# Hadamard transform of the gate and up weights: the first add and subtract over row blocks as GpSimd instructions in seven of eight groups

### Which function is being tuned?

```python
def _L0_ffn_ref(input, SU_ug, SU_dp, Wscale_ug, Wscale_dp, W_up, W_gate, W_down):
    n = SU_ug.shape[0]                       # 512
    x = input.reshape(-1, n)
    x = fwht(x * SU_ug) / SCALE              # Walsh-Hadamard over 512 columns
    x_up = x @ W_up.T * (Wscale_ug[:INTER] * SCALE)
    x_gate = x @ W_gate.T * (Wscale_ug[INTER:] * SCALE)
    x = jax.nn.silu(x_gate) * x_up
    x = fwht(x * SU_dp) / SCALE
    x = x @ W_down.T * (Wscale_dp * SCALE)
...
x = x + _L0_attn_ref(_layernorm(x, axis=-1), ...)
x = x + _L0_ffn_ref(_layernorm(x, axis=-1), ...)
x = x + _L1_attn_ref(_layernorm(x, axis=-1), ...)
x = x + _L1_ffn_ref(_layernorm(x, axis=-1), ...)
```

### Which lines change?

For every "u" group but the first, GpSimd makes the sum and the difference of the row blocks 0 and 2 and of 1 and 3 (`pair_sums`, two instructions of 128x1024 elements each) into a new tile `paired`. TensorE then needs two matmuls in place of four for each row block of the result. The next raw group is loaded once the sums are made. The instructions of the plain splits stay where they are.

```diff
+                paired = sb(prep_only, "paired", [P, 2, 2, 512])
...
+            u_at = [i for i, kind in enumerate(kinds) if kind == "u"]
+            pairs_at = {prep_places[4 * i - 2 + 2 * part]: (i, part) for i in u_at[1:] for part in range(2)}
...
                             g = group_of[i] + (2 if kinds[i] == "u" else 1)
-                            if m == 3 and g < kinds.count(kinds[i]):
-                                sp.wait_ge(S_pmm, 4 * i + 4)
+                            if m == (1 if kinds[i] == "u" and group_of[i] else 3) and g < kinds.count(kinds[i]):
+                                if kinds[i] == "u" and group_of[i]:
+                                    sp.wait_ge(S_pd, 2 * group_of[i])
+                                else:
+                                    sp.wait_ge(S_pmm, 4 * i + 4)
                                 load_raw(kinds[i], g)
...
                         if kinds[i] == "u":
-                            pe.wait_ge(S_raw[g % 2], 16 * (g // 2 + 1))
+                            if g == 0:
+                                pe.wait_ge(S_raw[0], 16)
+                            else:
+                                pe.wait_ge(S_pd, 2 * (g - 1) + m // 2 + 1)
                         else:
                             pe.wait_ge(S_bf, 4 * g + 4)
                         wait(pe, S_pl, 4 * (i - 1) + m + 1)
+                        if kinds[i] == "u" and g:
+                            for k in range(2):
+                                last = nc.tensor.matmul(PF[m][:, :], had[:, k * (m % 2), :], paired[:, m // 2, k, :],
+                                                        start=(k == 0), stop=(k == 1))
+                            last.then_inc(S_pmm, 1)
+                            return
...
+                    def pair_sums(i, part):
+
+                        g = group_of[i]
+                        pool.wait_ge(S_raw[g % 2], 16 * (g // 2 + 1))
+                        if g > 1:
+                            pool.wait_ge(S_pmm, 4 * u_at[g - 1] + 2 * part + 2)
+                        nc.gpsimd.tensor_tensor(paired[:, part, :, :], raw_u[:, g % 2, 0:2, :], raw_u[:, g % 2, 2:4, :],
+                                                ALU.subtract if part else ALU.add).then_inc(S_pd, 1)
...
+                                if state_at(c, n, m) in pairs_at:
+                                    pair_sums(*pairs_at[state_at(c, n, m)])
```

More of the change, by code:

```diff
@@ L211, in build @@
             S_wsc = sem("raw_scaled"); S_pmm = sem("prep_mm"); S_ph = sem("prep_hi"); S_pl = sem("prep_lo")
-            S_bf = sem("butterfly"); S_sel = sem("selectors")
+            S_bf = sem("butterfly"); S_pd = sem("pairs_summed"); S_sel = sem("selectors")
             S_su = [sem(f"up_stored{i}") for i in range(4)]; S_sd = [sem(f"down_stored{i}") for i in range(2)]
```

### What did one profiled run look like?

How to read it: one execution, slowest core, us unless ns; L and a number is a source line. 1 busy time by engine, 2 the same in 40 slices (tenths; PEclk the granted TensorE clock), 3 DMA queues, 4 the chain that set the end, 5 groups by cost and what they waited for, 6 DMA issues and landing times. The chain is left out here.

```text
span 1732.4 us, 19079 instructions
## 1 busy us (share of the span) xinstructions
PE 1503.9 (87%) x5792; PEld 1032.0 (60%) x5792; DVE 1062.3 (61%) x1591; ACT 586.8 (34%) x1034; POOL 794.1 (46%) x491
## 2 busy tenths in 40 slices
PE   6989966899948899988999899999992799999992
PEld 3344323577736677766887787778772455555551
DVE  4887688787898887889988755452453122222220
ACT  4444633344534335343423322121210122222220
POOL 3467853353644445634554325662276222222222
PEclk9999988999969999999999999999995899999996
DMA  6899663356644666657555568997760699999986
GB/s 203 255 279 279 195 221 130 97 160 196 202 142 149 200 218 219 218 170 245 189 183 167 150 200 275 374 322 233 233 204 25 184 314 312 323 321 322 322 227 126
DMA packets 193541, 380.41 MB, mean 220 GB/s; under 512 B 20994, under 2 KB 95106, under 8 KB 192944
## 3 DMA queue, kind: packets, MB, share of 16 engines
q1 hardware_dynamic: 164784, 321.71, 58.2%
q0 software_dynamic: 20032, 39.92, 9.7%
q10 hardware_dynamic: 8640, 17.73, 2.9%
HBM read 301.65 MB, written 124.35 MB: 246 GB/s over the span
## 5 line engine op out<-in xcount | busy, mean ns | idle before, releaser
L1450 POOL TENSOR_TENSOR y<-y,hc 128x2048 f32<-128x2048 f32 x64 | 293.2, 4581 | 249.0 <-DVE hc L1292 249.0
L588 PE MATMUL bank<-tokT,ring 128*128 128x512 f32 x768 | 307.3, 400 | 12.8 <-DVE xall L1147 6.9
L1274 DVE TENSOR_TENSOR_SCAN bx<-bank,state,bx 128x512 f32<-128x512 f32 x256 | 312.7, 1267 | 0.8
L590 PE MATMUL bank<-tokT,ring 128*128 128x512 f32 x768 | 302.0, 393 | 0.0
L589 PE MATMUL bank<-tokT,ring 128*128 128x512 f32 x768 | 301.7, 393 | 0.0
L938 ACT ACTIVATE bank<-dl,an 128x512 f32<-128x512 f32 x256 | 171.0, 684 | 329.6 <-DVE bx L1274 329.5
L1456 POOL TENSOR_TENSOR act<-th,act 128x512 fp32r<-128x512 f32 x96 | 126.3, 1315 | 269.0 <-ACT act L862 268.7
L817 PE MATMUL bank<-wgu,xeT 128*128 128x384 f32 x512 | 177.7, 490 | 0.0
L588 PEld LDWEIGHTS bank<-tokT,ring 128*128 128x128 f32 x768 | 145.7, 190 | 49.0 <-issue 17.4
L600 PE MATMUL bank<-ring,act 128*128 128x512 f32 x360 | 147.6, 410 | 22.7 <-DVE th L1136 17.4
L590 PEld LDWEIGHTS bank<-tokT,ring 128*128 128x128 f32 x768 | 145.6, 190 | 32.0
(11 more groups left out here) (147 smaller groups left out, 2032.3 us busy)
## 6 DMA issues: line engine op xcount, KB each, us to landing
ring<-w_all SPq DMA_DIRECT2D x288, 512.0 KB, 3.7
wgu<-wgu_in SPq DMA_DIRECT2D x64, 768.0 KB, 7.6
wde<-wd_in SPq DMA_DIRECT2D x64, 384.0 KB, 6.1
slots<-empty_in SPq DMA_DIRECT2D x16, 1154.0 KB, 8.2
xe<-slots ACTq DMA_DIRECT2D x60, 288.5 KB, 7.1
w_all<-staged_u SPq DMA_DIRECT2D x64, 256.0 KB, 3.2
w_all<-fst SPq DMA_DIRECT2D x48, 256.0 KB, 3.7
w_all<-staged_d SPq DMA_DIRECT2D x32, 256.0 KB, 4.0
```

The lines of the kernel that those rows point to most:

```text
L588: nc.tensor.matmul(b[:, :], w[:, k, 0, :], x[:, 0, k, :], start=(k == 0), stop=False)
L590: last = nc.tensor.matmul(b[:, :], w[:, k, 1, :], x[:, 0, k, :], start=False, stop=(k == KT - 1))
L1274: nc.vector.tensor_tensor_scan(bx[:, k, :], dA[k % 2][:, :], bx[:, k, :], state[:, k, n:n + 1], ALU.mult, ALU.add).then_inc(S_sc, 1)
L1450: nc.gpsimd.tensor_tensor(y[c % 2][:, :, :], y[c % 2][:, :, :], hc[:, :, :], ALU.add).then_inc(S_ya, 1)
```

### How long did it take before?

| | before |
|---|---|
| median of 3 runs | 1742.09 us (1740.38 to 1750.31) |
| profiled execution, its own time | 1734.25 us |
| its span in the profile | 1732.4 us |
| TensorE busy | 1503.9 us (87%) |
| VectorE busy | 1062.3 us (61%) |
| GpSimd busy | 794.1 us (46%) |
| ScalarE busy | 586.8 us (34%) |
| mean granted clock of TensorE | 0.945 of full speed |

### Did it help?

New time over old: 1.0067, so slower.

The kernel after takes 1757.62 us (median of 7 runs, 1753.24 to 1765.77). Seven runs of the kernel before, the three known ahead and four more, have a median of 1745.01 us. The ratio is 1.0067, with a 95% interval of 1.0045 to 1.0089: slower, by some 12 us.

The account below looks back on a forecast made before the run. TensorE was taken to set the first chunk's pace, with GpSimd becoming the limit after the change. A 5 us gain less a 2 us loss gave net 3 us, 1742 to 1739 us, range 1726 to 1753 us.

Parts of the forecast that it names:

- TensorE set the pace of the first chunk: First chunk, 57 to about 210 us: TensorE busy throughout three stretches while VectorE has idle time in each.
- The sums: GpSimd, first chunk: 14 new sums of 128x1024, each like the butterfly of that shape at 2354 ns, add 33 us.
- the matmuls that go: TensorE, gate and up groups: 112 of 256 records go, about 50 us, most of which can't be cashed.
- The two states behind 178 us: GpSimd additions from 178.33 to 217.14 us: two new sums make about 41 us of 38.8, a loss of 2 us.
- The eight states ahead of them: First chunk, ahead of 178 us: states without a butterfly fall to about 13 us, others by tenths; gain 5 us.
- The strongest way to the other side: First chunk: butterflies queue behind sums, TensorE waits, its clock falls; 12 us later, 1754 us; slower by over 0.5%: 0.20.
- the DMA share: First chunk: at 0.83 to 0.99, it leaves the eight earlier states a gain of less than 10 us.

### Why was the prediction wrong?

The prediction was 1739 us, 3 us faster, from 1726 to 1753 us; the kernel after took 1757.62 us, 0.67% slower than before (1.0045 to 1.0089). The main cause: the new GpSimd sums stand ahead of the additions to y and of the last butterfly pair of each down group in GpSimd's queue. In the trace of the first chunk this cost 4.3 us at state 4, where the late addition held up a small VectorE instruction, and 5.9 and 6.0 us at states 7 and 10, where TensorE waited 7.79 and 7.71 us for the late butterfly and VectorE 8.71 and 8.56 us for TensorE; less 2.7 us won elsewhere, that is 13.5 us. With the sums cut to next to no time the kernel took 1740.6 us (ratio 0.9989), and with all sums at full length, the last butterflies put ahead of the additions and one tiny VectorE instruction moved to ScalarE it took 1742.11 us (0.9991). So the 33 us of new work can be had for nothing; what costs is where it stands, and what waits behind it.

- The prediction had TensorE set the pace of the first chunk from 57 to about 210 us. This failed. It was read from TensorE's busy time, 16.00 of 16 us in two stretches and 15.00 of 15 in a third. Up to state 3 the kernel after, with matmuls gone, keeps the pace of the kernel before to 0.1 us, and only states 5, 6 and 9 gained, 2.7 us in all. In the kernel before the product at a state's end waited for TensorE at states 5, 6, 7 and 10 only, for 0.78, 0.59, 1.14 and 3.28 us, 5.8 us in all; at state 5 it also waited 0.85 us for ScalarE's copy of a bank that TensorE fills. At states 5 and 6 these waits add up to 2.2 us, and 2.1 us were won there. At states 7 and 10 a faster TensorE finds the last butterfly unfinished (it waited 3.45 us for it at state 7 with the sums cut short). TensorE was full, and yet little waited for it.
- The sums were put at 2354 ns each and 33 us in all, and the matmuls that go at about 50 us. This is right for the sums (14, 32.9 us). TensorE's busy time fell by only 29 us: the halved matmuls that are left took 547 ns a record in place of 444 ns, and TensorE's other matmuls grew by 7 us.
- The two states behind 178 us were to lose 2 us, because GpSimd would be the limit there. This term was mis-sized: from the addition behind state 8 to the one behind state 10 it took 44.2 us, where 41 were forecast and 38.8 were measured before. The loss of 5.4 us is 6.0 us at state 10, one wait of TensorE for the late butterfly, less 0.6 us won at state 9. The sum took GpSimd's busy time for the length of the stretch. That busy time came out as forecast, 41.0 us, and yet GpSimd was idle for 3.2 us of the stretch. (In the kernel before it was idle for 2.3 us of the 38.8, and not for under 2.) The sum left out the chain behind it: sum, butterfly, addition, last butterfly, TensorE's matmuls, the broadcast behind them in its program, and VectorE's product.
- The eight states ahead of them were to gain 5 us, the ones with a butterfly a few tenths each. This failed by most: they lost 8.1 us. The jumps at states 4 and 7 were losses of 4.3 and 5.9 us. The last butterfly pair ended 7.3 us later at state 7 (165.2 us against 157.9), and VectorE waited 8.71 us for TensorE. With the sums of two groups undone, those that stand in states 6 and 9, the jumps at states 7 and 10 went and the one at state 4 moved to state 5, though the whole time stayed at 1.0053 (1.0031 to 1.0075); with the sums of state 3 undone as well the kernel took 1737.52 us (0.9971) and beat the kernel before.
- The prediction left out VectorE's TENSOR_SCALAR on 128x4, which was held up by GpSimd's addition and took 1.08 us before and 4.46 us after. The late addition to y behind state 3, at 103.35 us in place of 99.08 us, laid itself over it. With the butterfly pair ahead of that addition it lasted 9.06 us, and moving it to ScalarE took the kernel from 1.0045 to 0.9991.
- The strongest way to the other side was that the butterflies queue behind the sums, TensorE waits ahead of the broadcast, its clock falls, and the chunk ends 12 us later, 1754 us. This is what happened at states 7 and 10, and I gave it one chance in five and a price just outside the range. That its 12 us come near to the 13.5 us is partly luck, as it held nothing of the 4.3 us at state 4. The clock has a small part: the eight matmul records behind the wait took 2.0 us more than before at state 7 and 1.2 us more at state 10. The mean clock isn't what costs: with four matmuls per row block again the granted clock went back to 0.92 to 1.00 and the ratio was 1.0093, and with the sums cut short it stayed at 0.88 and the ratio was 0.9989. A later start of the butterfly could have been worked out from GpSimd's timeline, since both sums of a state and the addition stand ahead of it.
- That the DMA share leaves less than 10 us of gain wasn't put to the test: the largest gain of a run, with the sums of three groups undone, was 0.29%.

The range ended at 1753 us. Part of the miss is the reference: the three runs of before that it started from had a median of 1742.09 us, the seven in the end 1745.01 us.

Two things stay open. With two groups undone the trace shows 3.2 us lost in the first chunk and 3.5 us at the end of the scans, but the ratio is worth 9 us. And no run had the matmuls halved without any instruction on GpSimd, so what that alone would bring is taken from the run with the short sums.

### What carries over to other kernels?

An engine that is busy all the time isn't the bound as long as nobody waits for it: look at what the chain's slowest member (here VectorE) waited for, from that engine and from those that wait for it in turn, and add up these waits; that is a first estimate of what less work can bring. Before giving work to an in-order engine with idle time, list what stands behind it in its queue, and follow the next consumer of each item; the idle time in front of a wait is no free slot if the item behind it is needed early. And if a mixed change loses, try the order of the queue before undoing the work.

### What did the runs show of the hardware?

A small VectorE TENSOR_SCALAR (128x4, fp32, from SBUF to SBUF) can be held up while GpSimd runs a two-input instruction. Over the whole kernel before, the twelve of this kind took 0.17 us at the shortest and 0.38 us at the median. The one behind state 3 took 0.94, 1.07 to 1.08, 4.46, 4.57 and 9.06 us in the kernels above, and in each of them it ended 0.02 to 0.08 us behind the end of one of GpSimd's instructions. The longest outlasted three of them in a row and ended behind the third (112.69 and 112.62 us). The shortest got in between two that also stood back to back (it ended at 103.74 us, the first of them at 103.72 us); why one got in and the other didn't stays open. VectorE's product, with one input in SBUF and one in a bank, ran at its usual 2.29 us beside the same train. The Trainium skill, in "SBUF — State Buffer", section "Who interferes with whom", names the port pair that VectorE and GpSimd share, which `tensor_scalar` can ask for, and says that the one that comes second is blocked in full. The traces agree, and show besides that the block can last over several instructions of the other engine, 9.06 us here.

A TensorE that waits is also slower for a while afterwards: eight records of a down group took 3.60 us when TensorE came to them busy, with a granted clock of 1.00 of full speed (2.4 GHz), and 5.61 and 5.40 us behind waits of 7.79 and 3.45 us for GpSimd, with 0.65 and 0.68. Those are averages over two levels: from 163.0 to 165.2 us, towards the end of the wait of 7.79 us, the granted clock was 0.50 (1.2 GHz). Behind a wait of 1.89 us eight records took 3.70 us, at 1.00. From 57 to 217 us the granted clock was 0.98 in the kernel before and 0.88 after. The Trainium skill, in "TensorE: Matmul & The Clock Gate", section "HAM oscillation — how this bites in real kernels", describes bursts of matmuls that begin at the lower clock behind a wait, and the traces agree. Work taken from TensorE that only lets it wait earlier can thus cost time: with half of the matmuls of seven groups gone and the butterfly ending within 0.3 us of before, it took 18.56 us from the product of state 6 to that of state 7, in place of 17.63.
